# State updates of three channels at once, rows stored by channel in blocks of 32 features, the residual joined early

## The chip, the cores and the metric

The kernel runs on all 8 cores of one Trainium2 chip. Each pair of cores works on one of four batch rows: 128 tokens of 2048 values. Both cores of a pair compute the same first three stages, and each then half of the last stage's output columns. Nothing is passed between cores. The metric is the device time of the slowest core, in microseconds. Three timed runs of the kernel before gave 515.72, 516.39 and 517.99; the median is 516.39.

A core has five engines with a queue of instructions each: TensorE (PE, its weight loads PEld), VectorE (DVE), ScalarE (ACT), GpSimd (POOL) and SyncE (SP, which issues DMAs). They wait for each other by semaphores alone.

## The reference

The layer has four parts: an attention over 512 features with 4 channels, an MLP in the same form, a grouped-query attention with 4-bit weights over all 2048 values, and a routed feed-forward. The first two read the state (`rat_read`) and write it back (`rat_write`). The change lies in the write:

```python
def rat_write(res, y, wod_w, wab_w, wab_b, du_w, du_b):
    o_d = y @ wod_w.T
    A_B = y @ wab_w.T + wab_b
    out, delta_low = o_d[..., :H], o_d[..., H:]
    ...
    delta = softplus(delta_low @ du_w.T + du_b)
    hs = res.reshape(b, l, HS, RH, C)
    ...
    A_neg = -softplus(A_logit)
    A_bar = exp(delta * A_neg)
    B_bar = (A_bar - 1.0) / (A_neg - SSM_EPS) * B_proj
    B_bar_skip = delta * B_skip
    A_full = concatenate([A_bar, ones_like(A_bar[..., :1])], axis=-1)
    B_full = concatenate([B_bar, B_bar_skip], axis=-1)
    return (hs * A_full + out * B_full).reshape(b, l, H * C)
```

Here H = 512 features, C = 4 channels, RH = 16, HS = 32. Three channels (AC = 3) decay by A_bar; the fourth only gets out * delta * B_skip added. A feature's four channels are neighbours in `res`. After the MLP part the result is added to the layer's input, x.

## The kernel before

The 128 tokens lie on the partitions. R ("residual" in the profile) holds x, H ("hidden") the state; both are 128 x 2048 with the four channels of a feature side by side, so that one channel is every fourth word. Four stages follow each other: attention (names with a_), MLP (m_), grouped-query attention (g_), feed-forward (f_). Each stage writes out one program for each engine, in order, and ends in a barrier of all engines (class Stage).

Weights come as tiles of 128 x 512 through a ring of 24 buffers, which SyncE fills as far ahead as buffers are free. For the float stages ScalarE rounds a tile to a high part (WH, L221), and VectorE or GpSimd subtracts it from the tile for the low part (WL, L230); eight slots of each exist. TensorE multiplies high by high, low by high and high by low (L245 to L247). In the MLP stage GpSimd has the first eight tiles and then every third one (tile number mod 3 = 2); VectorE has the others, and between them, in the written order, the unit products L969 (`units`) for which TensorE waits at L1050.

The class Write is the update of the state. ScalarE prepares two softplus functions (`scalar`, L477 to L489). VectorE (`vector`) makes decay and coefficient (L507 to L511, 48 columns each), delta (L514, into G's fourth part), and then for each of three channels of 512 features:

- L518: delta * decay into G; ScalarE makes a = Exp(-G) of it (L494)
- L522: factor (a - 1) * coefficient into B
- the state times a: channels 0 and 1 on GpSimd (L561), channel 2 on VectorE (L527)
- in the MLP stage alone, L532: R gets the decayed state added
- L536: factor times out, where out is ScalarE's copy of the product bank (L497)
- L544: the sum into the state (attention) or into R (MLP)

GpSimd (`pool`) does the fourth channel besides: delta * skip (L556), times out (L564), and the sum (L569). In the MLP stage `join_last` (L549) adds the fourth channel of H to R at the start. The decay operand of L518 and the coefficient of L522 lie as (feature in 16, channel), so that one channel's 16 values are every third word, repeated over 32 groups.

Of the kernel before, what the change touches and what calls it, by code (L numbers as in the profile page):

```python
# [420 lines left out]
class Write:  # L421
# [3 lines left out]

    def __init__(self, s, arena, H, R, G, B, ident, side_bias, DU):
        self.H, self.R, self.G, self.B, self.ident, self.side_bias, self.DU = H, R, G, B, ident, side_bias, DU
        self.X = H if R is None else R
# [3 lines left out]
        self.out = arena.sb("out_tok", [P, FEAT])  # L432
# [12 lines left out]
        self.decayed_pool = s.sem("w_decayed_pool")  # L445
        self.decayed_dve = s.sem("w_decayed_dve")
        self.joined = s.sem("w_joined")
        self.factor_done = s.sem("w_factor")
        self.out_copied = s.sem("w_out_copied")
        self.multiplied = s.sem("w_multiplied")  # L450
        self.last_joined = s.sem("w_last_joined")
        self.skip_steps = s.sem("w_skip_steps")
        self.added = s.sem("w_added")

    def channel(self, x, c):
        return x[:, :].rearrange("p (n c) -> p c n", c=C)[:, c, :]

    def grouped(self, x):
        return x.rearrange("p (s r) -> p s r", r=RH)

    def per_group(self, x):
        return x.unsqueeze(1).broadcast_to([P, HS, RH])

    def of_channel(self, x, c):
        return self.per_group(x[:, :].rearrange("p (r c) -> p r c", c=AC)[:, :, c])
# [37 lines left out]
    def vector(self, eng, pre):  # L503
# [47 lines left out]
    def pool(self, eng):  # L551
# [14 lines left out]
        if self.R is not None:  # L566
            eng.wait_ge(self.last_joined, 1)
# [1503 lines left out]
def _tile(w, k, n):  # L2071

    return w[k * P:(k + 1) * P, n * NT:(n + 1) * NT]
# [139 lines left out]
```

## Time and profile before

| what | before |
|---|---|
| profiled execution (span of the slowest core) | 516.4 us |
| timed runs, median (range) | 516.39 us (515.72 to 517.99) |
| spans of the eight cores in the profile | 505.9 to 516.4 us |
| PE busy | 415.7 us (81%) |
| DVE busy | 422.7 us (82%) |
| POOL busy | 311.8 us (60%) |
| ACT busy | 302.5 us (59%) |
| data moved by DMA | 122.26 MB, mean 237 GB/s |

The shares are means over four stages that have different limits, so they say little of a single stage. The stages of core 0, by the first TensorE instruction behind each barrier: attention from the start to 94.1 us, MLP to 185.9, grouped-query attention to about 455, feed-forward to the end. The kernel moves most of its data in the third stage. All rows below are of core 0, the slowest one.

### The profile page before, as it was taken

How to read it: one execution, taken by the hardware profiler on the slowest of the kernel's cores; microseconds unless marked ns; L12 is line 12 of the kernel's file. 1: busy time of each engine (PE TensorE's matmuls, PEld its weight loads, DVE VectorE, ACT ScalarE, POOL GpSimd, SP SyncE). 2: the span in 40 equal slices, each digit the busy share in tenths (PEclk: the TensorE clock that was granted, in tenths of full speed). 3: DMA queues.
4: the chain of work that ended last, by engine and by line, in shares of the span. 5: the costliest groups of instructions: out<-in, count | busy, mean ns of one | idle time of the engine just before them, and what ended most of it. 6: DMA issues, size and time to landing. Idle time of an engine off the chain costs nothing. (4 is left out here: it accounts for less than half of the span.)

```text
span 516.4 us, 11314 instructions; the slowest of 8 cores (505.9 to 516.4 us)
## 1 busy us (share of the span) xinstructions
PE 415.7 (81%) x3969; PEld 363.5 (70%) x3969; DVE 422.7 (82%) x999; ACT 302.5 (59%) x896; POOL 311.8 (60%) x260
## 2 busy tenths in 40 slices
PE   2859891777899258997989989788989999759786
PEld 2838681755688258887978878777887887648574
DVE  2877639457855986789999999999999999876996
ACT  0445651447656114766666677677787886454761
POOL 0353006564432515887877887877797899743752
PEclk9969897789887667887668799999999999978989
DMA  7999920157864048999979999989999999990001
GB/s 178 341 343 309 325 87 0 23 154 232 278 218 159 0 106 283 284 342 339 302 269 305 331 316 308 326 284 304 328 321 337 341 312 329 349 329 37 1 0 43
DMA packets 37725, 122.26 MB, mean 237 GB/s; under 512 B 7442, under 2 KB 7954, under 8 KB 37412
## 3 DMA queue, kind: packets, MB, share of 16 engines
q1 hardware_dynamic: 34434, 120.45, 71.7%
q10 hardware_dynamic: 3234, 1.09, 1.0%
q8 instruction: 32, 0.52, 0.5%
q14 instruction: 25, 0.20, 0.2%
HBM read 120.99 MB, written 0.52 MB: 235 GB/s over the span
## 5 line engine op out<-in xcount | busy, mean ns | idle before, releaser
L1704 PE MATMUL g_bank<-g_low_XH,ring 128*128 128x128 f16 x768 | 107.5, 239 | 13.7 <-DVE g_low_acc L1427 12.9
L230 POOL TENSOR_TENSOR WL<-ring,WH 128x512 fp32r<-128x512 f32 x54 | 75.1, 1404 | 68.4 <-ACT WH L221 68.3
L1427 DVE SCALAR_TENSOR_TENSOR g_low_acc<-g_bank,g_low_ST,g_low_acc 128x128 f32<-128x128 f32 x380 | 102.2, 339 | 9.4 <-PE g_bank L1705 7.7
L1705 PE MATMUL g_bank<-g_low_XL,ring 128*128 128x128 f16 x768 | 107.6, 240 | 0.0
L1704 PEld LDWEIGHTS g_bank<-g_low_XH,ring 128*128 128x128 fp8e4 x768 | 82.7, 108 | 19.7 <-issue 16.2
L1705 PEld LDWEIGHTS g_bank<-g_low_XL,ring 128*128 128x128 fp8e4 x768 | 83.4, 109 | 1.5 <-issue 1.3
L221 ACT ACTIVATE WH<-ring 128x512 fp32r<-128x512 f32 x116 | 68.1, 626 | 24.9 <-PE f_bank L247 14.1
L230 DVE TENSOR_TENSOR WL<-ring,WH 128x512 fp32r<-128x512 f32 x62 | 58.2, 968 | 26.4 <-ACT WH L221 26.1
L1378 POOL TENSOR_TENSOR g_low_acc<-g_low_acc,g_z 128x512 f32<-128x512 f32 (+1 forms) x54 | 67.8, 1255 | 13.9 <-ACT g_z L1602 7.0
L1704 PE MATMUL g_bank<-g_CH,ring 128*128 128x128 f16 x512 | 62.1, 219 | 6.4 <-DVE g_low_acc L1427 2.0
L1427 DVE SCALAR_TENSOR_TENSOR g_acc_o<-g_bank,g_low_STO,g_acc_o 128x128 f32<-128x128 f32 x248 | 66.3, 342 | 0.1
L1705 PE MATMUL g_bank<-g_low_CL,ring 128*128 128x128 f16 x512 | 61.9, 219 | 0.6 <-issue 0.6
L1602 ACT ACTIVATE g_z<-g_bank,g_low_ST 128x128 f32<-128x128 f32 x176 | 50.1, 402 | 16.5 <-PE g_bank L1705 16.3
L1378 POOL TENSOR_TENSOR g_low_acc<-g_low_acc,g_low_z 128x512 f32<-128x512 f32 (+1 forms) x40 | 51.7, 1293 | 12.9 <-ACT g_low_z L1602 6.9
L1704 PEld LDWEIGHTS g_bank<-g_CH,ring 128*128 128x128 fp8e4 x512 | 49.6, 98 | 13.9 <-issue 10.2
L1705 PEld LDWEIGHTS g_bank<-g_low_CL,ring 128*128 128x128 fp8e4 x512 | 50.0, 98 | 2.3 <-issue 2.1
L1378 POOL TENSOR_TENSOR g_acc_o<-g_acc_o,g_z 128x512 f32<-128x512 f32 x34 | 44.3, 1309 | 8.0 <-ACT g_z L1602 3.2
L1602 ACT ACTIVATE g_low_z<-g_bank,g_low_ST 128x128 f32<-128x128 f32 x132 | 37.6, 396 | 16.5 <-PE g_bank L1705 16.4
L1602 ACT ACTIVATE g_z<-g_bank,g_low_STO 128x128 f32<-128x128 f32 x128 | 35.9, 418 | 10.4 <-PE g_bank L1705 10.4
L1378 POOL TENSOR_TENSOR g_acc_o<-g_acc_o,g_low_z 128x512 f32<-128x512 f32 x26 | 33.8, 1305 | 4.2 <-ACT g_low_z L1602 1.7
L1602 ACT ACTIVATE g_low_z<-g_bank,g_low_STO 128x128 f32<-128x128 f32 x92 | 26.1, 415 | 6.8 <-PE g_bank L1705 6.8
L301 PE MATMUL a_bank<-identity 128*128 128x128 f32 x168 | 23.7, 297 | 5.7 <-DMA identity<-in_ident 5.7
(345 smaller groups left out, 908.9 us busy)
## 6 DMA issues: line engine op xcount, KB each, us to landing
ring<-in_g_stream SPq DMA_DIRECT2D x160, 512.0 KB, 7.5
ring<-in_m_stream SPq DMA_DIRECT2D x26, 512.0 KB, 19.2
ring<-in_f_stream SPq DMA_DIRECT2D x24, 512.0 KB, 18.6
ring<-in_a_stream SPq DMA_DIRECT2D x8, 512.0 KB, 15.4
residual<-in_x SPq DMA_DIRECT2D x4, 256.0 KB, 5.3
early<-in_a_read SPq DMA_DIRECT2D x1, 1024.0 KB, 12.3
early<-in_m_read SPq DMA_DIRECT2D x1, 1024.0 KB, 6.0
early<-in_g_scale_rows SPq DMA_DIRECT2D x1, 768.0 KB, 6.5
```

The lines of the kernel that those rows point to most:

```text
L221: eng.activation(self.WH[n % PART_SLOTS][:, :], self.tile(name, t), ACT.Copy).then_inc(self.hi_done, 1)
L230: eng.tensor_tensor(self.WL[n % PART_SLOTS][:, :], self.tile(name, t), f32(self.WH[n % PART_SLOTS][:, :]), ALU.subtract).then_inc(self.lo_ ...
L301: eng.matmul(bank[:, 0:P], ident[:, :], ident[:, :], start=True, stop=True)
L1378: pool.tensor_tensor(dst, dst, src, ALU.add).then_inc(z_added, 1)
L1427: dve.scalar_tensor_tensor(out=dst, in0=src, scalar=scale, in1=dst, op0=ALU.mult, op1=ALU.add)\
L1602: last = act.activation(dst, bank[:, (2 * e + j) * P:(2 * e + j + 1) * P], ACT.Copy, scale=scale)
L1704: pe.matmul(y, codes[:, c], high, start=True, stop=False)
L1705: mm = pe.matmul(y, codes[:, c], low, start=False, stop=True)
```

## The change

The rows x are brought by the host in another order: blocks of 32 features, in each block first the 32 values of channel 0, then those of channel 1, and so on (`ORIG`). All weights that meet these columns are reordered on the host to fit, the result is put back there, and the decay and coefficient columns are put by channel (`_by_channel`). So a channel is now 16 runs of 32 neighbouring words, and the 16 values of a channel's decay are neighbours.

The update is written as h + (a - 1)(h + out * coefficient), for three channels in one instruction: 1536 columns, or two halves of 768. VectorE takes out from its PSUM bank, and ScalarE's copy of it is gone. GpSimd keeps the fourth channel, whose product with the skip factor VectorE now starts. In the MLP stage the join R + H becomes four GpSimd instructions of 512 neighbouring columns between its low parts, behind tiles 13, 17, 21 and 25 of the count.

```diff
+    def __init__(self, s, arena, H, X, G, B, ident, side_bias, DU):
+        self.H, self.X, self.G, self.B, self.ident, self.side_bias, self.DU = H, X, G, B, ident, side_bias, DU
...
+    def rows(self, x):
+
+        return x[:, :].rearrange("p (g c i) -> p c g i", c=C, i=P // C)
+
+    def blocks(self, x):
+
+        return x.rearrange("p c (g i) -> p c g i", i=P // C)
+
+    def groups(self, x):
+
+        return x.rearrange("p c (s r) -> p c s r", r=RH)
+
+    def of_rows(self, x, groups):
+
+        return x[:, :].rearrange("p (c r) -> p c r", r=RH).unsqueeze(2).broadcast_to([P, AC, groups, RH])
...
+    def half(self, x, n):
+        return x[:, :, n * FEAT // 2:(n + 1) * FEAT // 2]
+
     def decays(self, eng):
-        for c in range(AC):
-            eng.wait_ge(self.arg_done, c + 1)
-            eng.activation(self.G[:, c, :], self.G[:, c, :], ACT.Exp, scale=-1.0).then_inc(self.a_done, 1)
-
-    def copy_out(self, eng, bank):
-        eng.activation(self.out[:, :], bank[:, :], ACT.Copy).then_inc(self.out_copied, 1)
+        for n in range(2):
+            eng.wait_ge(self.arg_done, n + 1)
+            a = self.half(self.G[:, 0:AC, :], n)
+            eng.activation(a, a, ACT.Exp, scale=-1.0).then_inc(self.a_done, 1)
...
-    def vector(self, eng, pre):
+    def vector(self, eng, pre, out_bank, wait_out, wait_joined=None):
...
-        for c in range(AC):
-            eng.tensor_tensor(self.grouped(self.G[:, c, :]), self.grouped(self.G[:, AC, :]),
-                              self.of_channel(self.decay, c), ALU.mult).then_inc(self.arg_done, 1)
-        for c in range(AC):
-            eng.wait_ge(self.a_done, c + 1)
-            eng.scalar_tensor_tensor(out=self.grouped(self.B[:, c, :]), in0=self.grouped(self.G[:, c, :]), scalar=-1.0,
-                                     in1=self.of_channel(self.cn, c), op0=ALU.add, op1=ALU.mult)\
-               .then_inc(self.factor_done, 1)
-        last = AC - 1
-        h = self.channel(self.H, last)
-        eng.tensor_tensor(h, h, self.G[:, last, :], ALU.mult).then_inc(self.decayed_dve, 1)
-        if self.R is not None:
-            for c in range(AC):
-                eng.wait_ge(*((self.decayed_dve, 1) if c == last else (self.decayed_pool, c + 1)))
-                x = self.channel(self.R, c)
-                eng.tensor_tensor(x, x, self.channel(self.H, c), ALU.add).then_inc(self.joined, 1)
-        eng.wait_ge(self.out_copied, 1)
-        for c in range(AC):
-            eng.wait_ge(self.factor_done, c + 1)
-            eng.tensor_tensor(self.B[:, c, :], self.B[:, c, :], self.out[:, :], ALU.mult).then_inc(self.multiplied, 1)
-        for c in (last, *range(last)):
-            if self.R is not None:
-                eng.wait_ge(self.joined, c + 1)
-            else:
-                eng.wait_ge(*((self.decayed_dve, 1) if c == last else (self.decayed_pool, c + 1)))
-            eng.wait_ge(self.multiplied, c + 1)
-            x = self.channel(self.X, c)
-            eng.tensor_tensor(x, x, self.B[:, c, :], ALU.add).then_inc(self.added, 1)
-
-    def join_last(self, eng):
-
-        x = self.channel(self.R, AC)
-        eng.tensor_tensor(x, x, self.channel(self.H, AC), ALU.add).then_inc(self.last_joined, 1)
+        groups = HS // 2
+        for n in range(2):
+            delta = self.half(self.G[:, AC:, :], n).broadcast_to([P, AC, FEAT // 2])
+            eng.tensor_tensor(self.groups(self.half(self.G[:, 0:AC, :], n)), self.groups(delta), self.of_rows(self.decay, groups),
+                              ALU.mult).then_inc(self.arg_done, 1)
+        wait_out(eng)
+        skip = self.side[:, SIDE_SKIP:SIDE_SKIP + RH].unsqueeze(1).broadcast_to([P, HS, RH])
+        eng.tensor_tensor(self.B[:, AC, :].rearrange("p (s r) -> p s r", r=RH), out_bank[:, :].rearrange("p (s r) -> p s r", r=RH),
+                          skip, ALU.mult).then_inc(self.skip_out, 1)
+        eng.tensor_tensor(self.groups(self.B[:, 0:AC, :]),
+                          self.groups(out_bank[:, :].unsqueeze(1).broadcast_to([P, AC, FEAT])),
+                          self.of_rows(self.cn, HS), ALU.mult).then_inc(self.weighted, 1)
+        eng.wait_ge(self.weighted, 1)
+        eng.tensor_tensor(self.blocks(self.B[:, 0:AC, :]), self.blocks(self.B[:, 0:AC, :]), self.rows(self.H)[:, 0:AC], ALU.add).then_inc(self.weighted, 1)
+        eng.wait_ge(self.weighted, 2)
+        for n in range(2):
+            eng.wait_ge(self.a_done, n + 1)
+            b = self.half(self.B[:, 0:AC, :], n)
+            eng.scalar_tensor_tensor(out=b, in0=self.half(self.G[:, 0:AC, :], n), scalar=-1.0, in1=b,
+                                     op0=ALU.add, op1=ALU.mult).then_inc(self.moved, 1)
+        if wait_joined:
+            wait_joined(eng)
+        for n in range(2):
+            eng.wait_ge(self.moved, n + 1)
+            x = self.rows(self.X)[:, 0:AC, n * KD // 2:(n + 1) * KD // 2, :]
+            eng.tensor_tensor(x, x, self.blocks(self.half(self.B[:, 0:AC, :], n)), ALU.add).then_inc(self.added, 1)
 
     def pool(self, eng):
 
-        eng.wait_ge(self.side_done, 1)
         eng.wait_ge(self.delta_done, 1)
+        eng.wait_ge(self.skip_out, 1)
         b = self.B[:, AC, :]
-        eng.tensor_tensor(self.grouped(b), self.grouped(self.G[:, AC, :]),
-                          self.per_group(self.side[:, SIDE_SKIP:SIDE_SKIP + RH]), ALU.mult).then_inc(self.skip_steps, 1)
-        for c in range(AC - 1):
-            eng.wait_ge(self.a_done, c + 1)
-            h = self.channel(self.H, c)
-            eng.tensor_tensor(h, h, self.G[:, c, :], ALU.mult).then_inc(self.decayed_pool, 1)
-        eng.wait_ge(self.out_copied, 1)
+        eng.tensor_tensor(b, b, self.G[:, AC, :], ALU.mult).then_inc(self.skip_steps, 1)
         eng.wait_ge(self.skip_steps, 1)
-        eng.tensor_tensor(b, b, self.out[:, :], ALU.mult).then_inc(self.skip_steps, 1)
-        eng.wait_ge(self.skip_steps, 2)
-        if self.R is not None:
-            eng.wait_ge(self.last_joined, 1)
-        x = self.channel(self.X, AC)
-        eng.tensor_tensor(x, x, b, ALU.add).then_inc(self.skip_steps, 1)
+        x = self.rows(self.X)[:, AC]
+        eng.tensor_tensor(x, x, b.rearrange("p (g i) -> p g i", i=P // C), ALU.add).then_inc(self.skip_steps, 1)
...
-        write = Write(s, ar, H, None, G, ar.over("XT", "B", [P, C, FEAT]), ident, side_bias, DU)
+        write = Write(s, ar, H, H, G, ar.over("XT", "B", [P, C, FEAT]), ident, side_bias, DU)
...
-            write.vector(dve, banks[5])
+            write.vector(dve, banks[5], banks[0], lambda eng: st.wait_used(eng, "a", A_TILES - 1))
...
-            st.wait_used(act, "a", A_TILES - 1)
-            write.copy_out(act, banks[0])
...
+    JOIN_AT, JOIN_EVERY = 13, 4
...
         @block.gpsimd
         def _(pool):
-            write.join_last(pool)
             for n in range(4):
                 st.low(pool, "m", n)
             read.pool(pool)
             for n in range(4, M_TILES):
                 st.low(pool, "m", n)
+                if JOIN_AT <= n < JOIN_AT + C * JOIN_EVERY and (n - JOIN_AT) % JOIN_EVERY == 0:
+                    cols = slice((n - JOIN_AT) // JOIN_EVERY * FEAT, ((n - JOIN_AT) // JOIN_EVERY + 1) * FEAT)
+                    pool.tensor_tensor(R[:, cols], R[:, cols], H[:, cols], ALU.add).then_inc(joined, 1)
+            pool.wait_ge(joined, C)
             write.pool(pool)
...
-            write.vector(dve, banks[5])
+            write.vector(dve, banks[5], banks[7], lambda eng: st.wait_used(eng, "m", M_TILES - 1),
+                         lambda eng: eng.wait_ge(joined, C))
...
-            st.wait_used(act, "m", M_TILES - 1)
-            write.copy_out(act, banks[7])
...
+ORIG = np.arange(D).reshape(KD, P // C, C).swapaxes(1, 2).reshape(-1)
```

The two places of the order that the prediction speaks of follow. First VectorE at the end of the attention stage (a_G: the three decays and delta, a_B: the work rows, a_bank: a PSUM bank), before:

```order
L514 SCALAR_TENSOR_TENSOR a_G<-a_bank,a_delta_log 128x512
L518 TENSOR_TENSOR a_G<-a_G,a_decay 128x512 x3
L522 SCALAR_TENSOR_TENSOR a_B<-a_G,a_coef 128x512 x3
L527 TENSOR_TENSOR hidden<-hidden,a_G 128x512
L536 TENSOR_TENSOR a_B<-a_B,a_out_tok 128x512 x3
L544 TENSOR_TENSOR hidden<-hidden,a_B 128x512 x3
```

And the same place of VectorE's program in the changed kernel:

```order
L512 SCALAR_TENSOR_TENSOR a_G<-a_bank,a_delta_log 128x512
L518 TENSOR_TENSOR a_G<-a_G,a_decay 128x3x256 x2
L522 TENSOR_TENSOR a_B<-a_bank,a_side 128x512
L524 TENSOR_TENSOR a_B<-a_bank,a_coef 128x1536
L528 TENSOR_TENSOR a_B<-a_B,hidden 128x1536
L533 SCALAR_TENSOR_TENSOR a_B<-a_G,a_B 128x3x256 x2
L540 TENSOR_TENSOR hidden<-hidden,a_B 128x3x8x32 x2
```

Thirteen instructions of 512 columns behind delta have become six of 768, two of 1536, and the skip product of 512. The MLP stage has the same list, with R in place of hidden in the last line; before, it had L532 three times besides.

Second GpSimd in the MLP stage, from the first barrier to the middle of the loop (WL_57 to WL_64 are the eight slots of low parts; left out are the first eight tiles), before:

```order
L549 TENSOR_TENSOR residual<-residual,hidden 128x512
...
L230 TENSOR_TENSOR WL_57<-ring,WH_49 128x512
L230 TENSOR_TENSOR WL_60<-ring,WH_52 128x512
L230 TENSOR_TENSOR WL_63<-ring,WH_55 128x512
L230 TENSOR_TENSOR WL_58<-ring,WH_50 128x512
L230 TENSOR_TENSOR WL_61<-ring,WH_53 128x512
L230 TENSOR_TENSOR WL_64<-ring,WH_56 128x512
```

And GpSimd in the same stretch of the changed kernel:

```order
L230 TENSOR_TENSOR WL_57<-ring,WH_49 128x512
L230 TENSOR_TENSOR WL_60<-ring,WH_52 128x512
L922 TENSOR_TENSOR residual<-residual,hidden 128x512
L230 TENSOR_TENSOR WL_63<-ring,WH_55 128x512
L230 TENSOR_TENSOR WL_58<-ring,WH_50 128x512
L922 TENSOR_TENSOR residual<-residual,hidden 128x512
L230 TENSOR_TENSOR WL_61<-ring,WH_53 128x512
L922 TENSOR_TENSOR residual<-residual,hidden 128x512
L230 TENSOR_TENSOR WL_64<-ring,WH_56 128x512
L922 TENSOR_TENSOR residual<-residual,hidden 128x512
```

These tiles are 8, 11, 14, 17, 20 and 23. One join at the start has gone, and four stand between the low parts: behind tiles 11, 17, 20 and 23.

## Rows read from the trace of the kernel before

**Rows 1.** Stretches: us, busy us (instructions) of PE, PEld, DVE, ACT, POOL, clock, DMA.
```profile
171.00:185.80 14.80, 0.00 (x0) 0.00 (x0) 13.82 (x13) 0.25 (x1) 4.35 (x3) 0.60 0.00 0
240.00:280.00 40.00, 33.56 (x364) 31.91 (x362) 37.24 (x108) 23.94 (x80) 32.38 (x27) 0.68 0.93 297
```

**Rows 2.** VectorE in order of time, MLP write: start, duration, line, operation.
```profile
164.51 0.69 DVE L514 SCALAR_TENSOR_TENSOR m_G<-m_bank,m_delta_log 128x512 f32<-128x512 f32 x1
165.24 4.86 DVE L518 TENSOR_TENSOR m_G<-m_G,m_decay 128x512 f32<-128x512 f32 x3
170.02 6.10 DVE L522 SCALAR_TENSOR_TENSOR m_B<-m_G,m_coef 128x512 f32<-128x512 f32 x3
176.05 1.05 DVE L527 TENSOR_TENSOR hidden<-hidden,m_G 128x512 f32<-128x512 f32 x1
177.01 3.03 DVE L532 TENSOR_TENSOR residual<-residual,hidden 128x512 f32<-128x512 f32 x3
179.91 1.92 DVE L536 TENSOR_TENSOR m_B<-m_B,m_out_tok 128x512 f32<-128x512 f32 x3
181.93 3.00 DVE L544 TENSOR_TENSOR residual<-residual,m_B 128x512 f32<-128x512 f32 x3
```

**Rows 3.** GpSimd's last instruction and ScalarE's first Exp, MLP write, in time order.
```profile
173.41 2.01 POOL L569 TENSOR_TENSOR residual<-residual,m_B 128x512 f32<-128x512 f32 x1
166.13 0.63 ACT L494 ACTIVATE m_G<-m_G 128x512 f32<-128x512 f32 x1 [2.81 <-DVE m_G L518]
```

**Rows 4.** In time order: attention write, MLP's first TensorE instruction, MLP's last product.
```profile
76.18 4.85 DVE L518 TENSOR_TENSOR a_G<-a_G,a_decay 128x512 f32<-128x512 f32 x3
89.93 2.98 DVE L544 TENSOR_TENSOR hidden<-hidden,a_B 128x512 f32<-128x512 f32 x3
94.08 3.36 PE L294 MATMUL m_bank<-identity,hidden 128*128 128x128 f32 x16 [14.44 <-PEq L142]
165.11 0.43 PE L247 MATMUL m_bank<-WH,m_UL 128*128 128x512 f32 x1
```

**Rows 5.** VectorE in time order, the third L522 alone.
```profile
173.96 2.16 DVE L522 SCALAR_TENSOR_TENSOR m_B<-m_G,m_coef 128x512 f32<-128x512 f32 x1
```

**Rows 6.** Single lines: operation, count, ns (least/median/most), first and last start.
```profile
L1910 DVE SCALAR_TENSOR_TENSOR f_own<-residual,f_half,f_own x1: 1273/1273/1273, 499.8 to 499.8; 128x1024 f32<-128x1024 f32 x1
L718 DVE TENSOR_TENSOR a_F<-a_bank,a_sincos x2: 406/408/409, 42.0 to 46.9; 128x256 f32<-128x256 f32 x2
L230 POOL TENSOR_TENSOR WL<-ring,WH x15: 1267/1290/1667, 112.0 to 161.6; 128x512 fp32r<-128x512 f32 x15
L549 POOL TENSOR_TENSOR residual<-residual,hidden x1: 2132/2132/2132, 94.1 to 94.1; 128x512 f32<-128x512 f32 x1
```

**Rows 7.** VectorE and GpSimd in time order, MLP loop.
```profile
120.68 0.68 DVE L969 TENSOR_TENSOR m_unit<-m_bank,m_gate 128x512 f32<-128x512 f32 x1
120.40 1.48 POOL L230 TENSOR_TENSOR WL<-ring,WH 128x512 fp32r<-128x512 f32 x1 [0.19 <-ACT WH L221]
125.29 3.25 DVE L230 TENSOR_TENSOR WL<-ring,WH 128x512 fp32r<-128x512 f32 x2
124.82 3.17 POOL L230 TENSOR_TENSOR WL<-ring,WH 128x512 fp32r<-128x512 f32 x2 [2.94 <-ACT WH L221]
136.82 0.68 DVE L969 TENSOR_TENSOR m_unit<-m_bank,m_gate 128x512 f32<-128x512 f32 x1
```

**Rows 8.** Waits from 110 to 165 us: total, times, longest.
```profile
PE m_bank L1050 <- DVE m_unit L969: 5.0, 3, 2.0
PEld m_bank L245 <- POOL WL L230: 1.1, 1, 1.1
```

**Rows 9.** Cores: span and mean granted clock.
```profile
core 0: 516.4 us, clock 0.872
core 7: 505.9 us, clock 0.924
```

**Rows 10.** SyncE's DMA issues in time order, grouped-query attention's reloads.
```profile
193.87 5.51 SPq L199 DMA_DIRECT2D ring<-in_g_stream  x4
```

More of the change, by code:

```diff
@@ L431, in __init__ @@
         self.log = arena.sb("delta_log", [P, FEAT])
-        self.out = arena.sb("out_tok", [P, FEAT])
         self.decay = arena.sb("decay", [P, RH * AC])
@@ L444, in __init__ @@
         self.a_done = s.sem("w_a")
[L445 to L451, printed above, removed]
+        self.skip_out = s.sem("w_skip_out")
         self.skip_steps = s.sem("w_skip_steps")
+        self.weighted = s.sem("w_weighted")
+        self.moved = s.sem("w_moved")
         self.added = s.sem("w_added")
[L455 to L465, printed above, removed]
+    def rows(self, x):
[6 more added lines that the diff above has]
+        return x[:, :].rearrange("p (c r) -> p c r", r=RH).unsqueeze(2).broadcast_to([P, AC, groups, RH])
     def add_bias(self, eng, src):
@@ L2083, in _read_tiles, with _by_channel @@
     h, outs, c = w.shape
-    full = np.zeros((h // 32, 32, c, P // 32, 32), w.dtype)
+    full = np.zeros((h // 32, c, 32, P // 32, 32), w.dtype)
     for i in range(32):
-        full[:, i, :, :outs, i] = w.reshape(h // 32, 32, outs, c)[:, i].transpose(0, 2, 1)
+        full[:, :, i, :outs, i] = w.reshape(h // 32, 32, outs, c)[:, i].transpose(0, 2, 1)
     pieces = full.reshape(KD, P, P)
     return pieces.transpose(1, 0, 2)
+def _by_channel(x):
+    return x.reshape(RH, AC, *x.shape[1:]).swapaxes(0, 1).reshape(x.shape)
 def _side(wod, wab):
     n = wod.shape[1]
-    A = wab[:RH * AC]
-    Bp = wab[RH * AC:2 * RH * AC]
+    A = _by_channel(wab[:RH * AC])
+    Bp = _by_channel(wab[RH * AC:2 * RH * AC])
     skip = wab[2 * RH * AC:]
@@ L2109, in _side_bias @@
     one[8] = 1.0
-    return np.concatenate([one, b[2 * RH * AC:], b[:2 * RH * AC]]).reshape(P, 1)
+    return np.concatenate([one, b[2 * RH * AC:], _by_channel(b[:RH * AC]), _by_channel(b[RH * AC:2 * RH * AC])]).reshape(P, 1)
 def _columns(g):
@@ L2144, in _gqa_layout @@
     sc = {m: np.asarray(i["L0_attn_scales_" + m]) for m in "qkvo"}
+    w = {m: x[:, ORIG] if m == "o" else x[ORIG] for m, x in w.items()}
+    sc["o"] = sc["o"][:, ORIG]
     tiles = []
@@ L2171, in _ffn_layout @@
     out = {}
-    cols = slice(half * OWN, (half + 1) * OWN)
-    base = np.asarray(i["L0_ffn_base_w"])[cols].T
+    cols = ORIG[half * OWN:(half + 1) * OWN]
+    base = np.asarray(i["L0_ffn_base_w"])[cols].T[ORIG]
     low = np.asarray(i["L0_ffn_B"])[:, cols].transpose(0, 2, 1).reshape(-1, OWN)
@@ L2194, in _layouts @@
         b, half = core // HALVES, core % HALVES
-        cores.append({**common, **halves[half], "x": np.ascontiguousarray(np.asarray(i["x"])[b]),
+        cores.append({**common, **halves[half], "x": np.ascontiguousarray(np.asarray(i["x"])[b][:, ORIG]),
                       "pos": np.ascontiguousarray(np.asarray(i["pos_BxS"])[b].reshape(P, 1))})
@@ L2211 @@
     parts = [r.results[core]["out"] for core in range(CORES)]
-    return np.stack([np.concatenate(parts[HALVES * b:HALVES * (b + 1)], 1) for b in range(BATCH)])
+    rows = np.stack([np.concatenate(parts[HALVES * b:HALVES * (b + 1)], 1) for b in range(BATCH)])
+    return np.ascontiguousarray(rows.reshape(BATCH, P, KD, C, P // C).swapaxes(3, 4).reshape(BATCH, P, D))
```

5 lines of the change are left out of this document (2 added, 3 removed).

## The prediction

> **What bounds the kernel now.** The chain of waits that ended last reaches back only to the last of the four stages, so I read the stages one by one. The view of the stretches comes first: from 171.0 to 185.8 us TensorE runs nothing, the DMA engines move nothing, and VectorE is busy 13.82 of 14.80 us [rows 1]. This is the residual update (the class Write) at the end of the MLP stage; the attention stage ends with another. Each stage ends in a barrier of all engines, so what VectorE still has to do there stands in the time in full: the next stage's first TensorE instruction starts at 94.08, after 14.44 us of idleness put down to the barrier [rows 4]. Next I read VectorE in order of time. In the MLP stage the update runs from L514 at 164.51 without a gap to the end of L544 at 184.93 [rows 2]; in the attention stage the same list without L532 ends at 92.91 [rows 4]. Both begin with L514, which stays as it is; the part behind it, from L518 on, is 165.24 to 184.93 = 19.69 us, and 76.18 to 92.91 = 16.73 us.
>
> Third, why these instructions are dear. There are two reasons. A two-input VectorE instruction held off by a GpSimd one takes as long as that one: the third L522 starts at 173.96 and takes 2.16 us, while GpSimd's L569 runs to 173.41 + 2.01 = 175.42; 175.42 to 176.12 is 0.70 us, what 512 columns take alone [rows 3, 5]. So the two engines alternate, and the later two L518 and the three L522 each pay a GpSimd instruction: the six of both lines take 4.86 + 6.10 us, where 0.64 each would be 3.84 [rows 2]. And the channels lie interleaved, every fourth word: L532 and L544 take 3.0 us for three, 1.0 each, against 1.92 for the three L536 whose operands are dense [rows 2].
>
> **Durations for the new instructions.** VectorE: 512 columns take 0.69 (L514) and free the engine after 0.61 to 0.64 (L536, three in 1.92); 1024 columns, two SBUF operands, take 1.27 (L1910) [rows 2, 6]. By the line through 512 and 1024, 768 columns take 0.98 and 1536 take 1.85, each freeing the engine 0.08 sooner. Broadcast in runs of 16 costs nothing extra: L718, 256 columns from PSUM against such an operand, takes 0.41 [rows 6]. GpSimd: 512 dense columns take 1.29 alone (median of L230), interleaved ones 2.13 (L549, with VectorE idle beside it) [rows 6].
>
> **The write, part by part, on the clock of the MLP stage.** From 165.24:
> - L518, two of 768 columns, GpSimd now idle because it also waits for L522: 2 x 0.90 = 1.80, to 167.04.
> - L522, skip product, one operand in PSUM: 0.61, to 167.65.
> - L524, 1536 columns, one operand in PSUM: 1.85, to 169.50. Beside it GpSimd starts its first instruction, L547, at about 167.76. An operand in PSUM keeps VectorE out of the alternation: the unit product L969, which reads a bank, takes 0.68 from 120.68 on, inside a GpSimd L230 that runs from 120.40 for 1.48 [rows 7].
> - L528, 1536 columns, both operands in SBUF. GpSimd has done L547 by 169.05 and is in L550 from 169.10; in runs of 32 words I take the dense 1.29, so until 170.39. The hold is 0.86, then 1.85: to 172.24. With the interleaved price for L550 (2.13) it is 0.84 more.
> - L533 twice and L540 twice, 768 each: 4 x 0.90 + 0.08 = 3.68; with 0.03 for a wait on its own engine ahead of L528 and of L533, the end is 175.95.
>
> That is 10.71 us in place of 19.69: 8.98 saved. In the attention stage the same list stands in place of 16.73: 6.02 saved. The difference between the two is the residual join L532 (3.03), which leaves the MLP's tail. Together 15.0 us.
>
> What I cost at nothing: the two Exp of 768 columns (0.63 for 512 [rows 3], so about 0.9 each) are done by 168, and VectorE asks for them after 172; uncovered, the second would cost 0.9. The copy of the output to SBUF on ScalarE goes; nothing on the path waited for it at its end. The output bank is read from PSUM and must be complete: TensorE's last product of it ends at 165.11 + 0.43 = 165.54 in the MLP stage [rows 4], before VectorE gets there at 167.0, and in the attention stage there are four such tiles instead of sixteen. Behind that wait stands only the rest of the update. The wait for the joins on VectorE and GpSimd comes some 30 us after the last join. Renumbering the channels on the host changes no instruction count elsewhere; normalisation, turning and products run over the same columns.
>
> **The joins.** One GpSimd instruction of 2.13 us at the MLP's start goes; I count no gain for it (at most the 2.13, if GpSimd's next work stood ready behind it). Four of 512 dense columns (1.29 each) come into the MLP's loop, behind tiles 11, 17, 20 and 23. GpSimd has idle time there, but VectorE pays: two L230 take 3.25 beside two GpSimd L230 of 3.17, where two alone would be 1.3 [rows 7, 2]. And VectorE is late for something: TensorE waits 5.0 us in three pieces for the unit product L969, which stands behind those L230 [rows 8]. Moving the rows by hand, one alternation at a time: the join behind tile 17 and the one behind tile 20 take GpSimd's turns against tiles 19 and 21; tile 23 and the last join then meet tiles 24 and 25, and the third unit product, at 136.82 now, comes 1.9 to 2.8 later. Bounds: nothing, if every join falls into idle time of both; 4 x 1.29 = 5.2, if VectorE waits a whole one each time. I take 2.0, nearer to the counted alternations. Of TensorE's other waits in the loop the longest behind that point is 1.1 us [rows 8], so I don't count any of it as regained.
>
> **Sum.** 516.4 (span of the profiled execution, which equals the median of the timed runs, 516.39) - 8.98 - 6.02 + 2.0 = 503.4 us. What follows moves as a whole: the first reload of the GQA stage is issued at 193.87, after that stage's own first products [rows 10], and moves with them; the 24 loads ahead of it move with the MLP loop by some 4 us, and DMA is at rest from 171 to 185.8 [rows 1], so they are in time.
>
> A rule against this change is weighed here. The row: L1910, a scalar_tensor_tensor with both tensors in SBUF, takes 1.27 for 1024 columns, hence one column in about 1.1 ns [rows 6]. The Trainium skill, Vector Engine (DVE) Microarchitecture Reference, section "Points that are easy to get wrong", says that this instruction with two SBUF sources that aren't bf16 runs at half throughput. By the row L533 costs 0.90, by the rule some 0.8 more; the trace does not agree with the rule, and the sum goes by the row.
>
> **Rivals.**
> - *L533 and L540 run at half rate*, because two sources with block steps, or a scalar_tensor_tensor over two SBUF tensors, can't be streamed. For it: the interleaved instructions do cost 1.0 where dense ones cost 0.64. Against it: L1910, and runs of 32 words are far from single words. Eight instructions of 768 columns, 0.80 more each: 6.4, at 509.8; for L533 alone 3.2, at 506.6. Chance 0.08.
> - *The joins cost their upper bound*, because VectorE is behind from tile 12 on and each join lands in its way: 3.2 more, at 506.6. Or they cost nothing: 501.4. Chance 0.10 and 0.12.
> - *TensorE's clock takes the gain back*: in the GQA stage the granted clock is already 0.68 from 240 to 280 us [rows 1], between its two levels of 1.2 and 2.4 GHz. If it fell further because the stages follow more closely, that stage would grow. The cores of this run give the price: core 0 at 0.872 ends at 516.4, core 7 at 0.924 at 505.9 [rows 9], 10.5 us for 0.052. It decides from a mean of 0.81 on the slowest core, where 13 us are lost; at 0.79 the time is about 520, slower than before. Against it: no product is added, and some 13 us of idleness among 516 is little. Chance 0.04 slower, 0.03 no change. The other way, a shorter idle stretch may spare the next stage a little of its low clock; that is in the lower end.
>
> **How the numbers follow.** The forecast, with L533 and L540 at full rate and joins between 1 and 4 us, has 0.63: its own range is 501 to 505.5. With free joins (0.12) it reaches to 499; half rate and dear joins (0.18) reach to 507 and 510. The range for 8 in 10 is 499 to 508. Above 0.5% (2.6 us, about what a measurement here can tell from no change) all cases but the clock are faster: faster 0.93, same 0.03, slower 0.04.
>
> **What would show it.** Right: the update behind L512 takes 10 to 11.5 us in both stages; L524 takes about 1.85 whatever GpSimd does; L528 is longer than 1.85 by what is left of L550; L533 and L540 take about 0.98 each; the third unit product is some 2 us later, counted from the MLP's start. Wrong: L533 near 1.7, L550 at 2, GpSimd's joins at 2, or a GQA stage that is longer from its first product to its last.

## The result, and the profile after

The changed kernel takes 502.47 us in the median of its runs (500.69 to 503.35), against 516.39 before: a ratio of 0.9712 (95% interval 0.9679 to 0.9746), 13.9 us less between the medians. Ratios and their intervals, here and below, leave out runs in which one die was held at a lower clock; medians and ranges are of all runs of a batch.

The rows that answer to [rows 2] come first: VectorE of the changed kernel in order of time, in the MLP stage's update (start, duration, line, operation; slowest core).

```profile
160.57 0.69 DVE L512 SCALAR_TENSOR_TENSOR m_G<-m_bank,m_delta_log 128x512 f32<-128x512 f32 x1
161.29 1.82 DVE L518 TENSOR_TENSOR m_G<-m_G,m_decay 128x768 f32<-128x768 f32 x2
163.04 0.68 DVE L522 TENSOR_TENSOR m_B<-m_bank,m_side 128x512 f32<-128x512 f32 x1
163.64 1.75 DVE L524 TENSOR_TENSOR m_B<-m_bank,m_coef 128x1536 f32<-128x1536 f32 x1
165.42 2.71 DVE L528 TENSOR_TENSOR m_B<-m_B,hidden 128x1536 f32<-128x1536 f32 x1
168.16 1.83 DVE L533 SCALAR_TENSOR_TENSOR m_B<-m_G,m_B 128x768 f32<-128x768 f32 x2
169.90 1.82 DVE L540 TENSOR_TENSOR residual<-residual,m_B 128x768 f32<-128x768 f32 x2
```

From L518 to the end it is 171.72 - 161.29 = 10.43 us, where it was 19.69. Beside it stand GpSimd's two instructions, in the same columns, with the idle time ahead of the first and what ended it in brackets:

```profile
163.90 1.27 POOL L547 TENSOR_TENSOR m_B<-m_B,m_G 128x512 f32<-128x512 f32 x1 [4.98 <-DVE m_B L522]
165.25 1.26 POOL L550 TENSOR_TENSOR residual<-residual,m_B 128x512 f32<-128x512 f32 x1
```

L547 lies whole inside L524, which reads the PSUM bank and takes what its width asks for. L528 has both operands in SBUF: it starts while L550 runs and ends 1.62 us after it (165.25 + 1.26 = 166.51, to 168.13). Its 2.71 us are 0.95 more than the 1.76 that 1536 columns take with GpSimd idle (a later run shows that number). ScalarE's two Exp are done long before L533 asks for them; the view of ScalarE has one row for both:

```profile
162.29 1.71 ACT L495 ACTIVATE m_G<-m_G 128x768 f32<-128x768 f32 x2 [2.91 <-DVE m_G L518]
```

In the attention stage (answering to the first two rows of [rows 4]) the list runs from 78.14 to 88.54, 10.40 us in place of 16.73. TensorE's rest ahead of the MLP's first product was 14.44 us on core 0 [rows 4] and is 8.11 there now (6.66 on core 2, now the slowest).

A table of stages over all eight cores, each stretch taken from the start of its first instruction to the end of its last, says what the rest of the program did. Means of the eight cores in us:

| stretch | before | after | difference |
| --- | --- | --- | --- |
| attention up to its update | 75.41 | 76.11 | +0.70 |
| attention update, from L518 | 16.77 | 10.39 | -6.38 |
| MLP, first TensorE instruction to L518 | 70.39 | 71.32 | +0.93 |
| MLP update, from L518 | 19.67 | 10.42 | -9.25 |
| gaps and the head of grouped-query attention | 9.17 | 8.97 | -0.20 |
| grouped-query attention | 258.81 | 259.02 | +0.21 |
| FFN | 60.88 | 60.51 | -0.37 |
| whole span | 511.10 | 496.75 | -14.35 |

The two updates give 15.63 us, nearly alike on all cores (10.39 to 10.43 after). What else moves by more than half a microsecond is the MLP ahead of its update, the place of the joins, and the attention stage, which the change doesn't touch ahead of its update: its length goes from 71.9 to 77.9 us among the cores of one execution of the kernel before, so +0.70 between two means is no finding.

The cores of the profiled execution (span, mean granted clock), as in [rows 9]:

```profile
core 2: 500.6 us, clock 0.881
...
core 6: 494.8 us, clock 0.914
```

The time is that of the slowest of eight, and which core that is changes from run to run: grouped-query attention alone takes 256.2 to 262.9 us on the eight cores after, and 256.7 to 263.2 before. The mean over the cores moves a little less (496.7 to 498.8 us in the four runs, where the time goes from 500.7 to 503.4), but it doesn't tell a single microsecond from noise either.

### The profile page after: what moved, and what is told of

It reads as the page before. It is cut to its first block and busy times, and to the rows that moved or that the text cites. A ratio compares the mean times of both kernels' runs of the same rounds, so it can differ in the third digit from the quotient of the medians.

```text
span 500.6 us, 11288 instructions; the slowest of 8 cores (494.8 to 500.6 us)
## 1 busy us (share of the span) xinstructions
PE 415.6 (83%) x3969; PEld 362.5 (72%) x3969; DVE 408.1 (82%) x988; ACT 300.2 (60%) x892; POOL 300.9 (60%) x257
## 3 DMA queue, kind: packets, MB, share of 16 engines
q10 hardware_dynamic: 3234, 1.09, 1.0%
## 5 line engine op out<-in xcount | busy, mean ns | idle before, releaser
L1687 PE MATMUL g_bank<-g_low_XH,ring 128*128 128x128 f16 x768 | 99.8, 229 | 17.7 <-DVE g_low_acc L1410 16.9
L1688 PE MATMUL g_bank<-g_low_XL,ring 128*128 128x128 f16 x768 | 99.9, 229 | 0.0
L1687 PEld LDWEIGHTS g_bank<-g_low_XH,ring 128*128 128x128 fp8e4 x768 | 78.4, 103 | 24.2 <-issue 20.4
L1688 PEld LDWEIGHTS g_bank<-g_low_XL,ring 128*128 128x128 fp8e4 x768 | 79.0, 103 | 1.4 <-issue 1.3
L301 PE MATMUL a_bank<-identity 128*128 128x128 f32 x168 | 26.6, 321 | 5.4 <-DMA identity<-in_ident 5.4
```

The source lines that it names most:

```text
L301: eng.matmul(bank[:, 0:P], ident[:, :], ident[:, :], start=True, stop=True)
L1687: pe.matmul(y, codes[:, c], high, start=True, stop=False)
L1688: mm = pe.matmul(y, codes[:, c], low, start=False, stop=True)
```

## The experiments

Three things had changed at once in the updates, and the prediction had sums but no proof for each: VectorE no longer alternates with GpSimd, the rows lie in blocks, and the instructions are wider. The joins' price in the loop was its least certain term. The theory was that alternation and row order carry the whole gain of both updates and width next to nothing; the rival, that wide instructions and the shorter chain of steps carry it. Of the joins: that the third unit product is late because of them; the rival, that TensorE's clock makes it late.

**Alternation alone: the kernel before, with GpSimd's part of both updates left out** (that part of the state update is missing from the output, and VectorE doesn't wait for it).

```
...
-        eng.tensor_tensor(self.grouped(b), self.grouped(self.G[:, AC, :]),
-                          self.per_group(self.side[:, SIDE_SKIP:SIDE_SKIP + RH]), ALU.mult).then_inc(self.skip_steps, 1)
-        for c in range(AC - 1):
-            eng.wait_ge(self.a_done, c + 1)
-            h = self.channel(self.H, c)
-            eng.tensor_tensor(h, h, self.G[:, c, :], ALU.mult).then_inc(self.decayed_pool, 1)
...
-        eng.tensor_tensor(b, b, self.out[:, :], ALU.mult).then_inc(self.skip_steps, 1)
...
-        eng.tensor_tensor(x, x, b, ALU.add).then_inc(self.skip_steps, 1)
+        pass
```

> The kernel before with GpSimd's part of both updates left out (the decay of channels 0 and 1 and the whole fourth channel are not computed). If the alternation with GpSimd makes L518 and L522 dear, all six take about 0.86 in place of up to 2.2, and the updates take 10.6 and 13.5 us in place of 16.8 and 19.7. If they are dear by their operands (broadcasts and steps of three words), they stay near 2 us each and the updates lose nothing.

The time was 504.23 us; VectorE's instructions in the MLP update of this kernel:

```profile
161.81 2.45 DVE L518 TENSOR_TENSOR m_G<-m_G,m_decay 128x512 f32<-128x512 f32 x3
164.16 2.42 DVE L522 SCALAR_TENSOR_TENSOR m_B<-m_G,m_coef 128x512 f32<-128x512 f32 x3
166.49 1.09 DVE L527 TENSOR_TENSOR hidden<-hidden,m_G 128x512 f32<-128x512 f32 x1
167.45 3.01 DVE L533 TENSOR_TENSOR residual<-residual,hidden 128x512 f32<-128x512 f32 x3
```

The three L518 and three L522 fall from 4.86 and 6.10 us [rows 2] to 2.45 and 2.42; L527 and the joins stay at 1.09 and 3.01. The updates take 10.68 and 13.56 us instead of 16.77 and 19.67: alternation cost 6.1 us in each. They aren't at 1.92 for three, as L536 is [rows 2]: they read the decay and the coefficient of one channel, every third word of a small tile. With these tiles ordered by channel, as the change has them, the run on width below has the same three products in 1.90. So the order of the small tiles is a cause of its own, 0.55 us for the three L518; for the three L522, with 2.42, it is taken to be as much.

**Row order alone, on the kernel before.** Everything else is as before; only the order of the rows' features, and with it the views of a channel, is the changed kernel's.

```
     def channel(self, x, c):
-        return x[:, :].rearrange("p (n c) -> p c n", c=C)[:, c, :]
+        return x[:, :].rearrange("p (g c i) -> p c g i", c=C, i=P // C)[:, c]
...
+ORIG = np.arange(D).reshape(KD, P // C, C).swapaxes(1, 2).reshape(-1)
...
```

> The kernel before with the new order of the rows alone. By the rows of before, each VectorE instruction on rows falls from 1.05 to 0.68 (four in the attention update, seven in the MLP's), and each alternation with L561 from 2.17 to about 1.9: updates of 14.6 and 16.4 us in place of 16.77 and 19.67, together 5.4 less, 511 us. If the order matters only together with the wide instructions, the updates stay within 0.5 us of 16.8 and 19.7.

Measured: 510.43 us (508.05 to 513.06), ratio 0.9896 (0.9847 to 0.9945). VectorE in this kernel's MLP update (its line numbers are three higher than in [rows 2]):

```profile
162.07 4.58 DVE L521 TENSOR_TENSOR m_G<-m_G,m_decay 128x512 f32<-128x512 f32 x3
166.58 5.59 DVE L525 SCALAR_TENSOR_TENSOR m_B<-m_G,m_coef 128x512 f32<-128x512 f32 x3
172.09 0.68 DVE L530 TENSOR_TENSOR hidden<-hidden,m_G 128x512 f32<-128x512 f32 x1
172.69 1.89 DVE L535 TENSOR_TENSOR residual<-residual,hidden 128x512 f32<-128x512 f32 x3
```

The row instructions fall from 1.05 to 0.68 and from 3.03 to 1.89 for three; the alternation stays (4.58 and 5.59, since GpSimd's own steps on rows are shorter too). The updates take 14.50 and 16.32 us, 2.3 and 3.35 less. The order of the rows is worth that much on the kernel before.

**The changed kernel with the rows in their old order.**

```
-        return x[:, :].rearrange("p (g c i) -> p c g i", c=C, i=P // C)
+        return x[:, :].rearrange("p (g i c) -> p c g i", c=C, i=P // C)
...
-ORIG = np.arange(D).reshape(KD, P // C, C).swapaxes(1, 2).reshape(-1)
+ORIG = np.arange(D)
...
```

> The changed kernel with the rows' old order, the four channels of a feature side by side; all instructions stay as wide. If the order of the rows is one of three causes, GpSimd's L550 takes 2.1 us in place of 1.26 and holds L528 longer, L528 itself takes 0.5 to 1.1 more, each L540 about 1.55 in place of 0.95: an update of 12.5 to 14 us in place of 10.4, twice, and 506.5 to 509.5 us. If the width of the instructions alone makes the gain, the update stays at 10.4 and the time at 502.5.

Measured: 508.48 us (505.07 to 512.51), ratio 0.9807 (0.975 to 0.9865). VectorE and GpSimd in the MLP update:

```profile
169.20 4.07 DVE L528 TENSOR_TENSOR m_B<-m_B,hidden 128x1536 f32<-128x1536 f32 x1
173.31 1.83 DVE L533 SCALAR_TENSOR_TENSOR m_B<-m_G,m_B 128x768 f32<-128x768 f32 x2
175.05 2.93 DVE L540 TENSOR_TENSOR residual<-residual,m_B 128x768 f32<-128x768 f32 x2
```

```profile
169.03 1.52 POOL L550 TENSOR_TENSOR residual<-residual,m_B 128x512 f32<-128x512 f32 x1
```

The update takes 12.9 us in both stages: 2.5 us come from the order of the rows. L533, which doesn't touch rows, is unchanged; the two L540 take 2.93 instead of 1.82. One number was expected wrongly: L550 was to take 2.1 us, by L549's 2.13 [rows 6], and takes 1.52. L549 had two interleaved operands, L550 one, and a dense m_B. In the kernel before with rows in blocks the same join at the MLP's start takes 1.26, so GpSimd, too, pays by the interleaved operand: 1.26 with none, 1.52 with one, 2.13 with two.

The Trainium skill, Vector Engine (DVE) Microarchitecture Reference, section "5.2 Measured stream behaviour on trn2", says that a port streams at its full rate only over runs of at least two adjacent words, and lists 1.7 to 2.5 ns a column where it hops at every element. The trace agrees in direction and size: two L540 of 768 columns take 2.93 us interleaved and 1.82 in blocks, which is 1.9 against 1.2 ns a column with the fixed part in.

**Width.** In this kernel each instruction of the update on VectorE and ScalarE works on one channel of 512 columns; the order of rows and GpSimd's part are the changed kernel's.

```
-        for n in range(2):
-            eng.wait_ge(self.a_done, n + 1)
-            b = self.half(self.B[:, 0:AC, :], n)
-            eng.scalar_tensor_tensor(out=b, in0=self.half(self.G[:, 0:AC, :], n), scalar=-1.0, in1=b,
+        for c in range(AC):
+            eng.wait_ge(self.weighted, AC + c + 1)
+            eng.wait_ge(self.a_done, c + 1)
+            b = self.B[:, c, :]
+            eng.scalar_tensor_tensor(out=b, in0=self.G[:, c, :], scalar=-1.0, in1=b,
...
```

> The changed kernel with every instruction of the update on one channel of 512 columns, three in place of one or two. If the width is worth only the fixed cost of an instruction, the five steps cost 3 x 0.61 = 1.83 each in place of 1.67 to 1.82, and the update takes 10.7 to 10.9 us in place of 10.4. If taking three channels at once is where the gain comes from, the update is at 13 us or more.

Measured in one run: 501.13 us. VectorE in the MLP update:

```profile
160.00 1.90 DVE L516 TENSOR_TENSOR m_G<-m_G,m_decay 128x512 f32<-128x512 f32 x3
...
162.42 1.88 DVE L523 TENSOR_TENSOR m_B<-m_bank,m_coef 128x512 f32<-128x512 f32 x3
164.21 2.82 DVE L528 TENSOR_TENSOR m_B<-m_B,hidden 128x512 f32<-128x512 f32 x3
166.96 1.88 DVE L533 SCALAR_TENSOR_TENSOR m_B<-m_G,m_B 128x512 f32<-128x512 f32 x3
168.76 1.88 DVE L540 TENSOR_TENSOR residual<-residual,m_B 128x512 f32<-128x512 f32 x3
```

Three of 512 take 1.88 where two of 768 take 1.82 and one of 1536 takes 1.75. Both updates last 10.61 to 10.64 us, 0.2 longer: "three channels at once" is worth that much, and the rival that width carries the gain falls. The other half of that rival, the new form of the update, was not run by itself. By count it makes VectorE's chain longer, not shorter: in the attention stage sixteen widths of 512 columns stand behind delta where thirteen stood, as VectorE now does the two channels that GpSimd had.

So the 6.1 us of the alternation are not a gain of 6.1 by themselves. An estimate of the attention update from these runs: 16.77, less 6.1 for the alternation, less 1.5 for the rows in blocks with the alternation gone (L527 from 1.09 to 0.68, L544 from 2.99 to 1.90), less 1.1 for the small tiles, plus 1.8 for three more widths at 0.61, plus 0.95 for the hold of L528, less 0.2 for the width, is 10.6; measured is 10.39.

**The joins out of the loop.** They move from behind tiles 11, 17, 20 and 23 to the last part of the loop, behind tile 47, past the last unit product.

```
-                if JOIN_AT <= n < JOIN_AT + C * JOIN_EVERY and (n - JOIN_AT) % JOIN_EVERY == 0:
+                for c in {48: (0, 1), 49: (2, 3)}.get(n, ()):
...
```

> The changed kernel with its four joins moved behind tile 47, where both GpSimd and VectorE have idle time (in the kernel before GpSimd stood idle for 6.8 us there). If the joins cost what the two traces show by the alternation of GpSimd and VectorE, the third unit product, 43.7 us behind the MLP's first TensorE instruction on the quick cores of the changed kernel, is back at 42.7, and the stretch from there to the update is about 0.8 us shorter: 501.7 us, a difference that the time alone can hardly tell. If the joins are free where they stand and the MLP is longer for another reason, the third unit product stays at 43.7 and nothing else moves.

Measured: 501.64 us (498.15 to 504.57), ratio 0.9725 (0.9683 to 0.9767), the changed kernel's within the intervals. The stages show what the time hides. Start of the four unit products, and of L518, from the MLP's first TensorE instruction, on cores whose clock came back early (below):

| kernel | 1st | 2nd | 3rd | 4th | L518 |
| --- | --- | --- | --- | --- | --- |
| before, core 2 | 26.6 | 34.4 | 42.7 | 50.3 | 69.72 |
| after, core 7 | 26.6 | 34.6 | 43.7 | 51.4 | 70.46 |
| joins late, core 6 | 26.6 | 34.4 | 42.8 | 50.4 | 69.77 |

So on cores of like clock the joins cost 0.9 to 1.0 us at the third unit product and 0.7 at the end of the loop, and with the joins out of the way that is back. It doesn't show as a gain of the whole kernel: on the other seven cores of the run with late joins the clock came back late (first product at 30.0 to 30.1), and on five of these it fell again behind the third product (on core 0 it is 0.50 from 132.9 to 136.2 us), so that L518 starts at 73.0 to 73.2 there, later than the 72.6 of the changed kernel's two late cores. The mean of this stretch over eight cores is 72.31 with late joins and 71.32 with the joins in the loop. The rows of the changed kernel show how they cost it. GpSimd from 116 to 128 us (slowest core):

```profile
116.89 1.48 POOL L230 TENSOR_TENSOR WL<-ring,WH 128x512 fp32r<-128x512 f32 x1 [0.20 <-ACT WH L221]
118.33 1.74 POOL L922 TENSOR_TENSOR residual<-residual,hidden 128x512 f32<-128x512 f32 x1
121.40 1.56 POOL L230 TENSOR_TENSOR WL<-ring,WH 128x512 fp32r<-128x512 f32 x1 [1.33 <-ACT WH L221]
122.92 1.73 POOL L922 TENSOR_TENSOR residual<-residual,hidden 128x512 f32<-128x512 f32 x1
124.61 1.72 POOL L230 TENSOR_TENSOR WL<-ring,WH 128x512 fp32r<-128x512 f32 x1
126.30 1.73 POOL L922 TENSOR_TENSOR residual<-residual,hidden 128x512 f32<-128x512 f32 x1
```

And VectorE's low parts ahead of the second and third unit product (L953):

```profile
121.14 4.07 DVE L230 TENSOR_TENSOR WL<-ring,WH 128x512 fp32r<-128x512 f32 x3
125.13 0.68 DVE L953 TENSOR_TENSOR m_unit<-m_bank,m_gate 128x512 f32<-128x512 f32 x1
125.73 2.85 DVE L230 TENSOR_TENSOR WL<-ring,WH 128x512 fp32r<-128x512 f32 x2
128.50 0.68 DVE L958 TENSOR_TENSOR m_UL<-m_bank,m_UH 128x512 fp32r<-128x512 f32 x1
129.10 5.16 DVE L230 TENSOR_TENSOR WL<-ring,WH 128x512 fp32r<-128x512 f32 x4
```

The three later joins, 1.73 each instead of the first one's 1.29, do alternate with low parts of VectorE: its two between 125.73 and 128.58 take 1.4 each. But GpSimd's low parts stood in VectorE's way before, too [rows 7], at 1.6 for one of VectorE's; only what the joins add to that is late, 1.0 us. The same place with the joins late, on core 6:

```profile
122.12 1.28 DVE L230 TENSOR_TENSOR WL<-ring,WH 128x512 fp32r<-128x512 f32 x2
123.57 0.69 DVE L958 TENSOR_TENSOR m_UL<-m_bank,m_UH 128x512 fp32r<-128x512 f32 x1 [0.18 <-ACT m_UH L997]
124.61 5.35 DVE L230 TENSOR_TENSOR WL<-ring,WH 128x512 fp32r<-128x512 f32 x4 [0.34 <-ACT WH L221]
```

With the joins in the loop the two low parts behind the second product take 1.57 us more (2.85 for 1.28), but 0.5 of that goes into idle time that VectorE had there (0.18 and 0.34), and the next four take 0.2 less (5.16 for 5.35). From the second product to the third it is 9.05 us in place of 8.36; the rest of the 1.0, some 0.2, stands ahead of the second. That TensorE's clock makes the third product late falls by the table: all three cores have the same first product, and from the first to the third the granted clock is 1.00 on each.

**Two attempts to go on.** The hold of L528 by L550 was left, 0.95 us. Here GpSimd's last add moves to VectorE's end, with the joins late as above:

```
...
+        eng.wait_ge(self.skip_steps, 1)
+        x = self.rows(self.X)[:, AC]
+        eng.tensor_tensor(x, x, self.B[:, AC, :].rearrange("p (g i) -> p g i", i=P // C), ALU.add)
...
-        x = self.rows(self.X)[:, AC]
-        eng.tensor_tensor(x, x, b.rearrange("p (g i) -> p g i", i=P // C), ALU.add)
```

> The changed kernel with late joins, and with GpSimd's last addition (the fourth channel) on VectorE behind the other three. If L528 is held only by GpSimd's L550, it takes 1.7 in place of 2.7, the added instruction costs 0.65, and the update takes 10.1 us in place of 10.4. With the joins out of the loop's first half the third unit product is at 42.8 on cores whose clock comes back early. Time about 1.4 us less than the control's, 501. If L528 is slow by its operands, it stays at 2.7 and the update takes 11.0.

VectorE in its MLP update:

```profile
166.64 1.76 DVE L528 TENSOR_TENSOR m_B<-m_B,hidden 128x1536 f32<-128x1536 f32 x1
...
171.92 0.68 DVE L543 TENSOR_TENSOR residual<-residual,m_B 128x512 f32<-128x512 f32 x1
```

L528 runs unheld at 1.76, and the added L543 takes 0.68 (0.60 to the engine): 10.08 us, 0.31 and 0.34 less in the two updates, as expected. Behind the MLP's update VectorE's first instruction of the next stage comes after 1.30 us where it was 0.95, and that stage's first product with weights 7.9 us behind the update in place of 7.6, which takes that gain back there; why isn't known. Measured: 501.22 us (498.02 to 503.94), ratio 0.9669 (0.9615 to 0.9723). The unchanged after-kernel ran beside it as a control:

> The changed kernel once more, as the control beside the next runs: 502.5 us, updates of 10.4 us; the third unit product 43.7 us behind the MLP's first TensorE instruction on cores whose clock comes back 2.9 us behind it, and some 3.4 us later on cores where it comes back later.

It took 503.9 us (502.37 to 508.44), ratio 0.9718 (0.9676 to 0.9759). The intervals of the two overlap, and the stages give at most 1 us of gain (0.31 in the attention update, 0.7 from the joins on cores of like clock; the mean MLP stretch up to its update is longer, 71.56 for the control's 71.18, as more cores have the late clock), so 2.7 us between medians isn't shown to be this edit.

The last run adds idle products of TensorE ahead of the MLP stage, on top of that:

```
-    WARM = (8, 16, 4, 4, 4, 4, 4, 4, 2, 4, 4, 2, 24)
+    WARM = (8, 16, 4, 4, 4, 4, 4, 4, 2, 4, 4, 2, 52)
...
-    WARM = (18, 20)
+    WARM = (18, 36)
```

> The kernel of the run before with TensorE kept busy by idle products nearly to the end of both updates (28 more in the attention stage, 16 more in the MLP stage). If the low clock at the MLP's start comes from TensorE's rest during the update, the clock stays up there, the first unit product comes at about 25 us in place of 26.6 or 30.1 on every core, and the time is 2 to 3 us less than without, 498.5. If the clock is given by something else, or the products cost it back in the third stage, the time stays at 501 or rises.

Its reason is a thing the stage table had turned up. In the profiled execution of the changed kernel the first unit product comes at 26.6 to 26.7 us on four cores, but at 30.1 on two (cores 0 and 5; 27.5 and 27.8 on the others). Stretches of the changed kernel on core 0 and on core 7, at like distance from their first MLP product, 89.23 and 86.17 (busy us (instructions) of PE, PEld, DVE, ACT, POOL, then granted clock, DMA share, GB/s):

```profile
92.00:98.60 6.60, 6.60 (x34) 6.60 (x32) 1.12 (x2) 3.62 (x8) 4.98 (x5) 0.50 0.23 79
89.00:95.60 6.60, 6.60 (x60) 6.60 (x59) 3.05 (x7) 5.40 (x11) 5.30 (x7) 0.99 0.23 79
```

Core 0 is at 0.50, the lower level of 1.2 GHz, core 7 at 0.99, the upper of 2.4 GHz, and in the same 6.60 us TensorE does 34 products on the one and 60 on the other. TensorE had rested 8.1 us on both. With more idle products, on core 1 of that kernel:

```profile
86.89 1.94 PE L294 MATMUL m_bank<-identity,hidden 128*128 128x128 f32 x16 [1.55 <-PEq L142]
```

```profile
92.00:98.60 6.60, 5.09 (x45) 4.66 (x43) 4.88 (x8) 2.61 (x6) 6.52 (x9) 1.00 0.50 160
```

The rest is 1.55 us, the sixteen turns take 1.94 us where they take 3.65 on core 0 of the changed kernel, the first unit product comes at 25.3 to 26.2 on all eight cores, and the MLP up to its update takes 69.50 us in the mean against 71.56 with the fewer idle products. So the rest ahead of the stage is what starts it at the lower clock, and without it 2.06 us come back there. The time says otherwise: 503.74 us (498.79 to 505.8), ratio 0.9709 (0.9654 to 0.9765). In the profiled execution cores 6 and 7 are the slowest:

```profile
core 3: 489.1 us, clock 0.932
...
core 6: 499.3 us, clock 0.885
core 7: 501.9 us, clock 0.871
```

Their grouped-query attention takes 263.0 and 264.3 us at a granted clock of 0.90 and 0.88, the other six's 257.0 to 259.2 at 0.94 to 0.97. Whether the added products are the cause of that, or it is the spread that this stage has in every kernel, isn't settled. In the kernel before, cores 0 and 1 stood at 0.89 in that stage, so such a pair needs no added products; but with them both cores 6 and 7 have a mean clock under 0.89 in four of six timed runs, and in one of six without.

## Why the prediction came out, and where it did not

- **The bound.** That an update's end stands in the time in full held: 15.63 us less in the two updates, 14.35 less in the mean span, 13.9 less in the time.
- **The updates, -8.98 and -6.02.** Measured -9.25 and -6.38. The place of each instruction on the clock came out (L518 two in 1.82 where 1.80 stood, L522 0.60, L533 and L540 full rate). The estimate from the line through 512 and 1024 columns was high by little: 0.95 for 768 columns against 0.98, 1.75 for 1536 against 1.85, in all 0.3 us for an update.
- **L524 keeps out of the alternation, L528 pays for L550.** Both shown: 1.75 beside L547, and a hold of 0.95 where 0.86 was worked out. The run with GpSimd's add moved has L528 at 1.76. The Trainium skill, SBUF — State Buffer, section "Who interferes with whom", has this rule: a VectorE instruction with two inputs in SBUF contends with a GpSimd one that reads SBUF, and one of the two then waits for the whole of the other. The trace agrees in L528 (two in SBUF, held) and in L524 (one, not held).
- **The rule weighed against the change.** L533 with two tensors in SBUF takes 0.95 us for 768 columns, as L540, a plain addition, does. The rival of half rate (509.8 or 506.6) falls, and the measurement decides against the rule of the Trainium skill, Vector Engine (DVE) Microarchitecture Reference, section "Points that are easy to get wrong", for this instruction.
- **The joins, +2.0: the step that failed.** "The third unit product, at 136.82 now, comes 1.9 to 2.8 later" did not happen: it comes 1.0 later (42.7 to 43.7 from the stage's start), and the end of the loop 0.75. The error was to charge each alternation counted at a whole GpSimd instruction, though GpSimd's own low parts stood in VectorE's way there before, and though 0.5 us of what is added falls into idle time of VectorE; and "I don't count any of it as regained" was too strict, as some 0.3 of it comes back behind the last unit product. The price for the true number is a forecast 1.2 us lower.
- **The interleaved price of L550, 2.13.** It stood in the prediction as the bound above. The run with interleaved rows shows 1.52, so the bound of 0.84 more would have been about 0.25. L549 was the wrong row to take it from: it has two interleaved operands.
- **The clock takes the gain back in grouped-query attention.** Not so: 258.81 and 259.02 us. But a loss by the clock came at the MLP's start, on two of eight cores and in part on two more. There the prediction had it the other way round ("a shorter idle stretch may spare the next stage a little of its low clock"): TensorE rested 14.4 us before and 8.1 or less after, and the clock came back late on more cores, not on fewer.
- **The sum.** 503.4 against 502.47 is nearer than its terms, by luck: the updates gave 0.6 more and the joins took 1.2 less, which alone would be 501.5, and 1.0 us of loss that the sum doesn't have stands against it. What that is stays open. In the means of the profiled executions the MLP stretch has +0.93, of which 0.75 are the joins, so that 0.2 are left for the late clock; the attention stage ahead of its update has +0.70, which the change doesn't touch; and the mean span falls by 0.4 more than the time of the slowest core.

## What to carry to other kernels

Where VectorE has the last work of a stage, look first for its instructions with two operands in SBUF that stand beside GpSimd's: each here paid for a GpSimd instruction, and giving GpSimd less, or reading one operand from PSUM at that time, weighs more than any packing of columns (6.1 us an update with GpSimd's share left out, of which some 1.8 go for the two channels that VectorE takes over, against 0.2). Then look at the innermost step of each operand: runs of 32 words in place of every fourth word took 1.05 us to 0.68 for 512 columns. And charge a piece of work that is moved into another loop only for what it adds to the alternation that is there already.

## What was not expected of the hardware

TensorE's clock at a stage's start differed between cores that ran the same program: after a like rest of 8.1 us it was back at 2.4 GHz within some 3 us of the first product on core 7, and on core 0 it was still at 0.50 up to 101.80, 12.6 us behind the first product, with TensorE busy for nearly all of that time, which puts the first unit product at 30.1 instead of 26.6 us. Before the change one core of eight had a part of it (28.6 us), although TensorE rested longer there, 14.4 us; in the run with the late joins it was seven of eight, in the run by channel all eight, two of them in part, in the control three. So the length of the rest alone doesn't decide it, and what does is open; that idle products in the rest remove it is shown by one kernel, and that they gain time is not.
